# Four LSTM groups one unit apart in the work order instead of in step

### Which function is being tuned?

```python
def lstm_last(Wih, Whh, bih, bhh, xs):          # xs [N, p, H]
    def step(carry, x_t):
        h, c = carry
        g = x_t @ Wih.T + h @ Whh.T + bih + bhh
        i, f, gg, o = jnp.split(g, 4, axis=-1)
        c = sigmoid(f) * c + sigmoid(i) * tanh(gg)
        h = sigmoid(o) * tanh(c)
        return (h, c), None
    ...                                          # scan over p, zero initial state

for p in range(1, 5):                            # MAX_SKIP = 4
    nw = Tv // p
    wins = h[:, :nw * p, :].reshape(Bv * nw, p, Hd)
    last = lstm_last(Wih[p-1], Whh[p-1], bih[p-1], bhh[p-1], wins)
    idx = jnp.arange(nw) * p + (p - 1)
    h = h.at[:, idx, :].set(last.reshape(Bv, nw, Hd))
return x + h
```

### What was edited?

One constant that builds `ORDER`:

```diff
-        BEHIND = (0, 0, 0, 0)
+        BEHIND = (0, 1, 2, 3)
         TURN = (0, 1, 2, 3)
         ROWS_AFTER, ROWS_APART = 5, 2
```

### Where does the old version spend its time?

The page is one execution under the profiler, slowest core; times in us unless marked ns, Lnnn a source line. Parts: engine busy times, 40 slices in busy tenths (PEclk is TensorE's granted clock), DMA queues, the critical chain, the costliest instruction groups (busy, mean ns, idle before and its releaser), DMA issues.

```text
span 509.0 us, 7760 instructions
## 1 busy us (share of the span) xinstructions
PE 441.1 (87%) x2725; PEld 389.3 (76%) x2725; DVE 381.1 (75%) x771; ACT 307.9 (60%) x545; POOL 115.5 (23%) x238
## 2 busy tenths in 40 slices
PE   2088997994499999999999999999789999999962
PEld 1077884443499998997688999999667889999962
DVE  3669888888375866546986877867999678687685
ACT  1257766924638354639966866766768577586640
POOL 1799800002644537200000000002410000000050
PEclk9999999998699999999999999999999999999996
DMA  9820000000000000000000000000112000000005
GB/s 247 214 68 1 0 0 1 1 0 0 0 1 1 1 0 2 1 0 1 1 1 0 1 1 1 2 1 0 38 52 78 0 1 0 1 3 1 0 1 165
DMA packets 21597, 11.31 MB, mean 22 GB/s; under 512 B 655, under 2 KB 21566, under 8 KB 21566
## 3 DMA queue, kind: packets, MB, share of 16 engines
q1 hardware_dynamic: 21484, 10.88, 7.8%
q10 hardware_dynamic: 82, 0.02, 0.0%
HBM read 6.71 MB, written 4.19 MB: 21 GB/s over the span
## 4 chain that ended last, share of the span: by engine, by line
PE 49%; DVE 30%; ACT 9%; POOL 6%; issue 3%; SPq 2%; DVEq 0%; ACTq 0%; POOLq 0%
PE ps L392 13%; PE ps L394 12%; PE ps L393 12%; ACT gate L758 6%; PE ps L472 5%; DVE gate L1006 5%; DVE h_lo L1074 3%; DVE gate L1059 3%; DVE cell L1057 3%; DVE h_hi L1068 3%; SPq L275 2%; DVE gate L1065 2%; DVE cell L1071 2%; POOL lnt L347 2%; DVE x_row L1032 2%
## 5 line engine op out<-in xcount | busy, mean ns | idle before, releaser
L758 ACT ACTIVATE gate<-ps,lbias 128x256 f32<-128x256 f32 (+2 forms) x312 | 159.8, 583 | 65.5 <-PE ps L394 39.2
L392 PE MATMUL ps<-h_hi,wl_hi 128*128 128x256 f32 (+2 forms) x312 | 104.8, 336 | 4.6 <-DVE h_lo L1074 3.9
L393 PE MATMUL ps<-h_lo,wl_hi 128*128 128x256 f32 (+2 forms) x312 | 102.8, 329 | 0.0
L394 PE MATMUL ps<-h_hi,wl_lo 128*128 128x256 f32 (+2 forms) x312 | 102.7, 329 | 0.0
L384 POOL TENSOR_TENSOR h_sum<-h_hi,h_lo 128x1024 f32<-128x1024 f32 x7 | 18.9, 2696 | 271.2 <-DVE h_lo L1074 264.4
L392 PEld LDWEIGHTS ps<-h_hi,wl_hi 128*128 128x128 f32 x312 | 59.2, 190 | 13.2 <-DVE h_lo L1074 8.4
L394 PEld LDWEIGHTS ps<-h_hi,wl_lo 128*128 128x128 f32 x312 | 59.1, 189 | 4.5
L393 PEld LDWEIGHTS ps<-h_lo,wl_hi 128*128 128x128 f32 x312 | 59.2, 190 | 4.0
L1059 DVE TENSOR_TENSOR gate<-gate 128x256 f32<-128x256 f32 (+2 forms) x48 | 26.8, 558 | 46.6 <-ACT gate L758 46.6
L392 PE MATMUL ps<-mid_hi,wl_hi 128*128 128x256 f32 (+2 forms) x192 | 59.8, 311 | 0.0
L393 PE MATMUL ps<-mid_lo,wl_hi 128*128 128x256 f32 (+2 forms) x192 | 59.7, 311 | 0.0
(11 more groups left out here) (147 smaller groups left out, 964.0 us busy)
## 6 DMA issues: line engine op xcount, KB each, us to landing
out_dram<-x_row SPq DMA_DIRECT2D x16, 256.0 KB, 2.6
x_row<-in_x_dram SPq DMA_DIRECT2D x6, 512.0 KB, 7.2
x_row<-in_x_dram SPq DMA_DIRECT2D x4, 256.0 KB, 4.2
raw_l<-in_L_gnn_Wih_dram SPq DMA_DIRECT2D x4, 256.0 KB, 3.8
raw_l<-in_L_gnn_Whh_dram SPq DMA_DIRECT2D x3, 256.0 KB, 5.1
raw_a<-in_adj_dram SPq DMA_DIRECT2D x1, 256.0 KB, 2.8
raw<-in_L_gnn_W_dram SPq DMA_DIRECT2D x2, 128.0 KB, 3.4
raw_g<-in_L_gnn_Wg_dram SPq DMA_DIRECT2D x2, 64.0 KB, 2.0
```

The costliest lines, as they stand in the source:

```text
L392: pe.matmul(dst, w_hi, m_hi, start=start, stop=False, skip_group_check=True)
L393: pe.matmul(dst, w_hi, m_lo, start=False, stop=False, skip_group_check=True)
L394: return pe.matmul(dst, w_lo, m_hi, start=False, stop=stop, skip_group_check=True)
L758: act.activation(gate[:, q, f, 0:cols], ps[:, 4 * (u % 2) + f, 0:cols], ACT.Tanh if f == 2 else ACT.Sigmoid, bias=lbias[:, col:col + 1]).t ...
```

### How long did it take before?

| what | us |
|---|---|
| median of 3 executions (510.3 to 512.38) | 510.41 |
| the profiled execution, its own time | 510.83 |
| its span | 509.0 |
| PE busy (TensorE, 2725 matmuls) | 441.1 |
| DVE busy (VectorE) | 381.1 |
| ACT busy (ScalarE) | 307.9 |
| POOL busy (GpSimd) | 115.5 |

### Did it help?

Change in run time: +3.2%.

The change made the kernel slower: 527.28 us against 510.6 us (four executions each), a ratio of 1.0315 with a 95% interval of 1.0273 to 1.0357. The prediction was 501.5 us.

What follows compares the result with a forecast made beforehand. It took TensorE as the bound, except where four units of first steps come together. Gains of 6, 3 to 4 and 2 us less 1 make about 10, taken as 9: 501.5 us, range 495.5 to 508.5.

Steps and rivals of the forecast that it cites:

- The stagger fills the dips at the first steps of lengths 3 and 4, 6 us: First steps of lengths 3 and 4: the stagger gives back about 3 us a turn, hence 6.
- Where the turns meet it gives back 3 to 4 us, VectorE staying the limit: Where the turns meet: only some 3 to 4 us given back, VectorE staying the limit for about four rounds.
- The start costs about 1 us: LSTM start: rounds of one and two units run at a unit's latency, about 5.3 us; costs about 1 us.
- The end is even, and two groups' additions that leave the tail give 2 us: Thin rounds at the end cost about what four groups ending together cost; two groups' additions leave the tail: 2 us gained.
- Slower, if sums stretch the thin rounds and single units leave TensorE idle at a lowered clock, 515 us: Both ends: sums stretch every thin round by 2 us, single units idle TensorE at lowered clock; about 515 us, chance 0.07.

### Why was the prediction wrong?

The main cause: the change moves the moment at which a finished group's rows are transposed from among units without a forget gate (the first steps of a window) to among units with one. The rows use PSUM banks 1 and 5, the forget gate's two banks, which stand idle while first steps are at work. In step, all four groups of the second turn then do first steps, and no gate waited for the rows; only the transposes of one group waited for the rows of the group ahead (5.0 us in three waits). Staggered, the next unit wants the bank at once. TensorE then waits for ScalarE to read the last forget gate ahead of the transposes (3.6 us in three waits) and for VectorE to read the rows behind them (9.2 us in four), and after the waits of 1.85 and 4.29 us it runs on at the lower of its two clocks. With nothing but the places of these four groups' rows moved back among first steps, the staggered kernel took 514.0 us in place of 527.3: 13.2 of the 16.7 us (11 to 15, as its ten executions fall into two bunches of five). With nothing but these rows moved among heavier units, the kernel in step went from 510.8 to 521.4 us.

Point by point:

- *The stagger fills the dips at the first steps of lengths 3 and 4, 6 us.* Right in mechanism, a little large: TensorE lost 4.9 us there in step and 0.3 staggered, 4.6 back. (Lost is here the time gone by in a part of the work less what its matmuls take in an unbroken stretch.)
- *Where the turns meet it gives back 3 to 4 us, VectorE staying the limit.* This is the step that failed. It cost 10.4 us there (8.1 lost in step, 18.5 staggered). The estimate weighed how much work each engine has in a round, and left out the one resource that the rows share with the gates. With the rows among light units the loss is 4.3 us, and 3.8 are then given back. That is the size that had been estimated, but not shown to be for its reason, and may be luck: VectorE then held nothing up in the stretches from 355 to 365 us (it was busy for 4.93 of 5 us, and TensorE was full), and the kernel in step, too, lost less there without its rows (2.5 us in place of 7.0 between 120 and 140 us of TensorE's own work, with the rows at heavier units). That the rows' banks are 1 and 5, and that a first step leaves just these out, could be read from the code.
- *The start costs about 1 us.* It cost 5.9. A unit's latency was taken (5.3 us) but not that the third unit of group 0 reads the second's result with one unit between: TensorE waits 5.8 us for it and then runs at half clock, 0.43 us a matmul of 512 columns. With the rows among light units and two units between, the wait was 2.8 us, and matmuls at 0.43 us followed it as well; the median fell by 3.3 us, of which the trace shows about one. So part of why the start costs what it does stays open.
- *The end is even, and two groups' additions that leave the tail give 2 us.* From the start of the last eight transposes on, the tail gave 3.3. Before it, 7.6 us more were lost than in step. The kernel in step with exactly this end took 6.1 us more (517.1 against 511.1), but with the units of each thin round the other way about, and one group's rows three units later, it took none (510.7), the shorter tail included. It isn't thin rounds that cost, but one group's two last units back to back, with GpSimd's sum in the chain between them: a wait of 3.97 us, of which the stretched product (2.55 us in place of 0.41) makes up 2.1.
- *Slower, if sums stretch the thin rounds and single units leave TensorE idle at a lowered clock, 515 us.* The idle time at a lowered clock came at both ends, the stretching by a sum only at the last one: at the start GpSimd ran no sum. By the count of TensorE's time the two ends lost 5.9 and 7.6 us more than in step. The larger part was not in it: the 14.2 us that the rows cost where the turns meet (18.5 less 4.3).

What the waits did through the clock is seen in the profile. After the wait of 4.29 us the matmuls of 512 columns came at 0.43 us each and the stretch from 405 to 410 us had a granted clock of 0.66, a mix of the two levels of 1.2 and 2.4 GHz. After the waits of 1.3 and 1.7 us for the first two groups' rows it stayed at 1.00. The Trainium skill, "TensorE: Matmul & The Clock Gate", section "What's actually happening", names the same two levels and says that an idle array falls back to the lower; by that, this trace agrees, with 0.43 against 0.23 us.

A product of 256 columns that takes 0.41 us took 2.55 while GpSimd's sum of 2.34 us ran. The Trainium skill, "GPSIMD Engine Reference", section "Key points", says that GpSimd shares its SBUF interfaces with VectorE and that instructions with two SBUF inputs are among those that contend; this trace agrees, as the product reads two such inputs. In the kernel before, each of the seven sums on GpSimd stretched one VectorE instruction in this way, one of them a cast with a single input (2.38 us in place of 0.29). The sums do not explain the slowdown where the turns meet, since they stayed when the rows were moved and the slowdown did not.

The costs together (13.2 us for the rows, 6.1 for the exact end, some 6 for the start) exceed the 16.7 us, because the stagger also gives back: 4.6 us inside the turns and, under the rows' cost, 3.8 where they meet. No run shows a staggered kernel that gains: with the rows moved back among first steps and the start pulled apart it took 510.7 us, as the kernel in step did (ratio 0.9998, 0.998 to 1.0017).

### What carries over to other kernels?

When an order of work is shifted, list what the small side jobs (rows out, stores, sums) borrow from the main work, PSUM banks above all, and ask whether that is still idle at the place where the new order puts them; balanced engine loads say nothing about it. Look also for the shortest distance between two dependent units, which ramps at both ends create, and not for the average. In a list of this kind those are single entries, and they decided the outcome here: 13 us hung on the places of four entries, 6 on the order of the last rounds.

### What had not been expected of the hardware

A drain, a wait in which TensorE runs empty, costs more than the wait itself. Where the turns meet, the changed kernel's waits come to 13.5 us (9.2 for the rows, 3.6 ahead of the transposes, 0.7 for an h), and TensorE lost 18.5 us. Part of the rest is the lower clock: the stretch from 385 to 390 us holds 15 matmuls of 512 columns, where an unbroken one holds 23 or 24. The kernel in step with the rows among heavy units shows the same: it waits 8.2 us for `x_row` in four waits and 2.1 us for ScalarE ahead of the transposes, 10.3 together, and by the count loses 14.8 us more than before between 140 and 190 us of its own work (17.2 against 2.4).
